# A DLRM tower on eight cores: a fifth looked-up chunk, and GpSimd making one-hots between its gathers

## The chip, the cores and the metric

The kernel runs on 8 cores of one Trainium2 chip, each core on its own 256 rows of a batch of 2048. The metric is the device time in microseconds (us) of the slowest core. No data passes between the cores.

## The reference

40 embedding tables of 32 columns are looked up by id, every pair of fields is joined by a weight matrix of its own, and the 780 results with 16 dense columns go through a small network. Cut to what matters:

```python
e = jnp.stack([tbl_0[ids[:, 0]], ..., tbl_39[ids[:, 39]]], axis=1)      # 2048 x 40 x 32
vi, vj = e[:, I_IDX, :], e[:, J_IDX, :]                                 # the 780 pairs i < j
z = jnp.einsum('bke,kef,bkf->bk', vi, W, vj)
h = jnp.concatenate([z, dense_ctx], axis=1)
h = jnp.maximum(h @ W_top1 + b_top1, 0.0)                               # 796 -> 512
h = jnp.maximum(h @ W_top2 + b_top2, 0.0)                               # 512 -> 256
y = h @ W_top3                                                          # 256 -> 1
```

Eleven tables have 1000 rows, nine have 1250; the other twenty have 12,500 or 125,000.

## The kernel before

Four fields make a chunk: 4 x 32 columns are the 128 partitions of `et[:, c, :]`, with the core's 256 batch rows along the free dimension. There are ten chunks, and they come to be in two ways.

**Looked-up ("hot") chunks.** Four chunks (`HOT_AT`, L30) hold fields with small tables. Their ids lie as int16 in every partition (`hot_ids`, a broadcast load of 256 KB a chunk, L426). A one-hot is a 128 x 1024 tile: for block k of 128 table rows, 1.0 where an id equals the row's number. VectorE makes it in one instruction (`compare`, L580), or ScalarE in two (`distance` L514, then `compare` L520); `ON_ACT` (L49) says which. TensorE multiplies the table rows by it and adds up over the 8 or 10 blocks (`look_up`, L653), and ScalarE takes the sum from PSUM into `et` (L528). That makes 8 + 8 + 10 + 10 = 36 lookups. The one-hots go round in `ONEHOT_SLOTS` = 10 slots.

**Gathered ("cold") chunks.** Six chunks are fetched by GpSimd with indirect DMAs, 8 to a chunk, 48 in all (L484), and VectorE turns a chunk around when its eight gathers have landed (`turn`, L592). Gathers 0 to 4 start at once, gathers 5 to 9 wait for lookups, and ahead of each of the other 38 GpSimd adds two tiles of 128 columns into a third that nobody reads (L483, the idle step). The last chunk, 9, is first needed by set 20.

**Sets.** The pair products are made in 25 sets of two groups. A set k is: `transform(k)` on TensorE (8 matmuls of weights by `et` into two of three PSUM slots, L676 and L680), two `products` on VectorE (128 x 1024, PSUM times `et`, L604), and `sum_products` on TensorE, which adds over partitions into `z_ps` (L697, L703). TensorE's order is written out in `work()` (L194): transform(k), the sums of set k - 1, the lookups of the set, then its parts; transform(k + 1) waits until the first product of set k is made (L667). Five sets (0, 3, 8, 15, 24) have a transform with longer matmuls in it ("own" sets below). Sets 0 to 5 also hold lookups 16 to 35 (`LOOKUPS_BESIDE`, L188).

**Parts.** The first layer of the network is added up in parts, as its z blocks come ready (`part`, L720): 12 parts of one or two matmuls (a block each) in three rounds, beside sets 6 to 9, 11 to 16 and 19 to 22 (`PART_AT`, L165). They use the PSUM bank `aux_ps`, which the lookups of chunks 1 to 3 have used before. ScalarE takes each part, and GpSimd adds rounds 1 and 2 to round 0 (L494).

**SyncE's queue** (L440 to L463) loads: the cold ids; ids and rows of chunks 0 and 1; ids 2, weights 0, rows 2, `pick`, weights 1, ids 3, rows 3, weights 2. Then it waits until the second cold chunk's gathers have landed (`gathered[1]`, L453) and loads weights 3 (448 KB), the first block of w1 (256 KB), b1, weights 4 (384 KB), the rest of w1 (1536 KB) and what is left. PE runs nine warm-up matmuls at the start (L733).

## Time and profile before

| | us |
|---|---|
| median of 3 runs | 118.29 (117.97 to 119.92) |
| the profiled execution | 117.41 |
| its slowest core (core 5), first to last instruction | 115.8 |
| the other seven cores | 107.9 to 112.2 |
| busy on core 5: TensorE, VectorE, ScalarE, GpSimd | 102.4, 81.6, 35.8, 73.4 |

The profile is one execution; all eight cores are recorded, and the page is that of the slowest. 1.6 us of the 117.41 lie outside that core's first and last instruction. A matmul in fp32 leaves two records, so eight matmuls count as 16. Starts are in us from the core's first instruction.

### The profile page before, as it was taken

To read this page: it belongs to the slowest core of one execution; us is meant where nothing else is said; L and a number is where in the kernel's file an instruction comes from. 1 tells how busy PE (TensorE), PEld (TensorE's weight loads), DVE (VectorE), ACT (ScalarE), POOL (GpSimd) and SP (SyncE) were. 2 spreads that over 40 slices of the span, in tenths; PEclk is the share of its full clock that TensorE was granted. 3 is DMA by queue.
4 is the path that set the end of the run, shared out by engine and by line. 5 is a ranking of instruction groups with operands and counts; after the bars stand their busy time and mean duration, and the time that the engine had idled before them with its cause. 6 is when DMAs were issued, how large, how long until landed. Compare 5 with 4: busy or idle time off the path is not lost.

```text
span 115.8 us, 2811 instructions; the slowest of 8 cores (107.9 to 115.8 us)
## 1 busy us (share of the span) xinstructions
PE 102.4 (88%) x1054; PEld 54.5 (47%) x1054; DVE 81.6 (71%) x93; ACT 35.8 (31%) x51; POOL 73.4 (63%) x99
## 2 busy tenths in 40 slices
PE   4968994989989997999989978998879999899991
PEld 3745752425544443443444434543426555445860
DVE  0339995198999985696997579588889877763510
ACT  4039954940479980210220110101021101101510
POOL 1377447898898988898888988889880222200000
PEclk9999999999999999999999999999999999999998
DMA  1999999401048999971100000000000000000000
GB/s 22 142 325 168 270 286 269 141 10 16 11 128 236 301 289 307 329 229 23 11 11 13 10 11 11 17 10 7 11 6 6 0 0 0 6 0 0 3 6 0
DMA packets 5189, 10.53 MB, mean 91 GB/s; under 512 B 1832, under 2 KB 2744, under 8 KB 5048
## 3 DMA queue, kind: packets, MB, share of 16 engines
q1 hardware_dynamic: 3464, 9.53, 29.1%
q0 software_dynamic: 1536, 0.79, 4.5%
q8 instruction: 9, 0.15, 0.5%
q10 hardware_dynamic: 176, 0.03, 0.2%
q14 instruction: 4, 0.03, 0.1%
HBM read 10.35 MB, written 0.00 MB: 89 GB/s over the span
## 4 chain that ended last, share of the span: by engine, by line
PE 73%; DVE 9%; issue 5%; DMA 5%; ACT 4%; SPq 0%; DVEq 0%; ACTq 0%
PE t_ps L680 23%; PE aux_ps L653 13%; PE z_ps L697 8%; DVE prod L604 7%; PE aux_ps L720 7%; PE z_ps L703 6%; DMA hot_ids_sb<-in_hot_ids 5%; PE t_ps L676 5%; PE t_ps L653 4%; PE t_ps L772 3%; PE t_ps L727 3%; ACT onehot L514 2%; ACT onehot L520 2%; DVE onehot L580 1%; PE aux_ps L727 1%
## 5 line engine op out<-in xcount | busy, mean ns | idle before, releaser
L604 DVE TENSOR_TENSOR prod<-t_ps,et 128x1024 f32<-128x1024 f32 x50 | 58.9, 1219 | 19.1 <-PE t_ps L680 17.6
L484 POOL DMA_INDIRECT rows<-in_tables,row_of x48 | 47.6, 993 | 14.5 <-issue 8.1
L680 PE MATMUL t_ps<-et,w 32*128 32x256 f32 x360 | 26.5, 402 | 3.5 <-DVE prod L604 2.9
L680 PEld LDWEIGHTS t_ps<-et,w 32*128 32x128 f32 x360 | 16.5, 184 | 14.3 <-issue 14.1
L580 DVE TENSOR_SCALAR onehot<-hot_ids_sb,numbers_sb 128x1024 f32<-128x1024 int16 (+1 forms) x25 | 17.8, 774 | 3.2 <-DMA hot_ids_sb<-in_hot_ids 3.2
L483 POOL TENSOR_TENSOR idle_to<-idle 128x128 f32<-128x128 f32 x38 | 19.5, 513 | 0.7
L653 PE MATMUL aux_ps<-onehot,hot_rows 128*32 128x256 f32 x212 | 17.5, 382 | 2.0 <-issue 0.8
L697 PE MATMUL z_ps<-prod,pick_sb 128*32 128x512 f32 x128 | 17.4, 603 | 0.0
L514 ACT ACTIVATE onehot<-hot_ids_sb,numbers_sb 128x1024 f32<-128x1024 int16 x11 | 12.5, 1141 | 5.4 <-DMA hot_ids_sb<-in_hot_ids 4.6
L653 PEld LDWEIGHTS aux_ps<-onehot,hot_rows 128*32 128x32 f32 x212 | 8.3, 109 | 11.1 <-issue 8.6
L720 PE MATMUL aux_ps<-z,w_sb 128*128 128x256 f32 x40 | 12.4, 415 | 0.0
L494 POOL TENSOR_TENSOR h_part<-h_part 128x256 f32<-128x256 f32 x8 | 5.7, 726 | 10.3 <-ACT h_part L528 10.3
L520 ACT ACTIVATE onehot<-onehot 128x1024 f32<-128x1024 f32 x11 | 11.6, 1058 | 0.9
L528 ACT ACTIVATE h_part<-aux_ps 128x256 f32<-128x256 f32 x8 | 3.1, 384 | 27.4 <-PE aux_ps L720 27.4
L720 PEld LDWEIGHTS aux_ps<-z,w_sb 128*128 128x128 f32 x40 | 6.4, 188 | 10.3 <-issue 10.0
L703 PE MATMUL z_ps<-prod,pick_sb 128*32 128x256 f32 x144 | 9.8, 386 | 0.0
L733 PE MATMUL t_ps<-z 128*128 128x256 f32 x18 | 6.2, 518 | 1.6 <-DVE z L611 1.6
L676 PE MATMUL t_ps<-et,w 64*128 64x256 f32 x40 | 5.7, 401 | 2.1 <-issue 1.6
L534 ACT ACTIVATE z<-z_ps 128x256 f32<-128x256 f32 (+1 forms) x5 | 2.3, 470 | 16.0 <-PE z_ps L703 9.1
L733 PEld LDWEIGHTS t_ps<-z 128*128 128x128 f32 x18 | 4.8, 273 | 2.6 <-issue 1.6
L703 PEld LDWEIGHTS z_ps<-prod,pick_sb 128*32 128x32 f32 x144 | 3.7, 109 | 4.7 <-issue 3.3
L653 PE MATMUL t_ps<-onehot,hot_rows 128*32 128x256 f32 x64 | 4.4, 382 | 1.4 <-DVE onehot L580 1.4
(30 smaller groups left out, 37.9 us busy)
## 6 DMA issues: line engine op xcount, KB each, us to landing
w_sb<-in_w SPq DMA_DIRECT2D x1, 1536.0 KB
hot_rows<-in_hot SPq DMA_DIRECT2D x2, 640.0 KB
hot_ids_sb<-in_hot_ids SPq DMA_DIRECT2D x4, 256.0 KB, 6.0
hot_rows<-in_hot SPq DMA_DIRECT2D x2, 512.0 KB
rows<-in_tables,row_of POOLq DMA_INDIRECT x48
w<-in_pairs SPq DMA_DIRECT2D x1, 704.0 KB
w<-in_pairs SPq DMA_DIRECT2D x2, 320.0 KB
w<-in_pairs SPq DMA_DIRECT2D x1, 576.0 KB
```

What stands on the lines that cost most here:

```text
L483: nc.gpsimd.tensor_tensor(idle_to[:, i - PACED_BY_LOOKUPS], idle[:, 0], idle[:, 1], ALU.add)
L484: nc.gpsimd.indirect_dma_start(rows[:, c, j, :], None, x["tables"], bass.IndirectOffsetOnAxis(ap=row_of[:, c, j:j + 1], axis=0),).then_inc ...
L514: nc.scalar.activation(to, hot_ids[:, c], ACT.Abs, bias=numbers[:, ROW_NUMBERS + k:ROW_NUMBERS + k + 1],).then_inc(distance_made, 1)
L520: nc.scalar.activation(to, to, ACT.Relu, bias=1.0, scale=-1.0).then_inc(onehot_made_act, 1)
L580: nc.vector.tensor_scalar(onehot[:, j % ONEHOT_SLOTS, first:PER, :], hot_ids[:, c, first:PER, :], numbers[:, k:k + 1], None, ALU.is_equal) ...
L604: nc.vector.tensor_tensor(prod[:, g % PROD_SLOTS].rearrange("p (b h) n -> p b (h n)", h=size), t_ps[g % T_SLOTS][:, :, :].rearrange("p b ( ...
L653: last = nc.tensor.matmul(bank_of(("look", c))[s * DIM:(s + 1) * DIM, 0:TB], hot_rows[:, j, s, :], onehot[:, j % ONEHOT_SLOTS, s, :], star ...
L676: last = nc.tensor.matmul(to, w[from_, at + n // 2, :], et[from_, chunk[1] + n // 2, :], start=True, stop=True, tile_position=(from_.start ...
L680: last = nc.tensor.matmul(to, w[from_, at, :], et[from_, chunk[1], :], start=True, stop=True, tile_position=(n * DIM, 0))
L697: last = nc.tensor.matmul(z_ps[tile * DIM:(tile + 1) * DIM, :], pick[:, SLOT[g], :], prod[:, g % PROD_SLOTS, 2 * v:2 * v + 2, :], start=(g ...
L703: last = nc.tensor.matmul(z_ps[u * DIM:(u + 1) * DIM, 0:TB], pick[:, SLOT[g], :], prod[:, g % PROD_SLOTS, u, :], start=(g == FIRST_OF[run] ...
L720: last = nc.tensor.matmul(aux_ps[:, 0:TB], w1[:, t, m * P:(m + 1) * P], z[:, t, :], start=(t == blocks[0]), stop=(t == blocks[-1]))
```

## The change

- **Chunk 7 is looked up** instead of gathered: 8 gathers and one turn fewer (40 and five), 10 lookups more (46), beside sets 6 to 11. `ON_ACT` has 13 entries for 11. SyncE loads ids 4 ahead of its wait, and 640 KB of rows 4 behind weights 3 and w1's early blocks.
- **Six one-hots on GpSimd** (28, 31, 33, 37, 40, 43), in three slots of their own, each in two halves of 512 columns, in place of the first twelve idle steps. The 18 idle steps left add 352 columns instead of 128. The other one-hots share 8 slots.
- **The ids of chunks 0 and 1** are no longer broadcast by a DMA: four partitions get them (8 KB), VectorE casts them, TensorE spreads them over all partitions with a matrix of ones, and VectorE and ScalarE copy them from PSUM. The load waits for a memset. Warm-ups are 3 and 3.
- **Parts**: two rounds for three. Round 0 now has three blocks to a part and runs beside sets 12 to 17, two blocks a set; w1's early load has three blocks (768 KB) for one.
- **Waits**: VectorE waits once a set, for both groups' transforms; TensorE waits for the first product of a set only through its next transform.
- The finds (row numbers) of cold chunks 2 and up move behind the first 16 lookups.

```diff
-HOT_AT = (0, 1, 3, 5)
+HOT_AT = (0, 1, 3, 5, 7)
...
-ON_ACT = [j in (4, 8, 13, 17, 20, 24, 27, 29, 31, 33, 35) for j in range(len(HOT_STEPS))]
+ON_ACT = [j in (4, 8, 13, 17, 20, 24, 27, 30, 34, 36, 39, 42, 45) for j in range(len(HOT_STEPS))]
+ON_POOL = (28, 31, 33, 37, 40, 43)
+POOL_SLOTS = 3
-ONEHOT_SLOTS = 10
+ONEHOT_SLOTS = 8
...
-WARM_UPS = 9
+WARM_UPS = (3, 3)
-PART_AT = (((6,), (7,), (8,), (9,)),
-           ((11, 11), (12, 12), (13, 14), (15, 16)),
+PART_AT = (((12, 12, 13), (13, 14, 14), (15, 15, 16), (16, 17, 17)),
            ((19, 19), (20, 20), (21, 21), (22, 22)))
-LOOKUPS_BESIDE = (6, 4, 2, 3, 3, 2)
+LOOKUPS_BESIDE = (6, 4, 2, 3, 3, 2, 2, 2, 1, 2, 2, 1)
-IDLE_COLUMNS = 128
+IDLE_SLOTS = 10
+IDLE_COLUMNS = 352
...
             sp.dma_start(cold_ids[:, :, :], x["cold_ids"]).then_inc(cold_ids_loaded, 16)
+            sp.wait_ge(cleared, 1)
+            sp.dma_start(first_ids[0:P:DIM, :, :], x["first_ids"]).then_inc(first_ids_loaded, 16)
             for h in range(2):
-                load_ids(h)
                 load_rows(h)
...
             load_w(2)
+            load_ids(4)
             sp.wait_ge(gathered[1], 16 * BLOCKS)
             load_w(3)
             sp.dma_start(w1[:, 0:EARLY_BLOCKS, :], x["w1"][:, 0:EARLY_BLOCKS, :]).then_inc(w1_loaded[0], 16)
             sp.dma_start(b1[:, :], x["b1"]).then_inc(w1_loaded[0], 16)
+            load_rows(4)
             load_w(4)
...
+            def half_onehot(n, half):
+                j = ON_POOL[n]
+                c, k = HOT_STEPS[j]
+                if half == 0:
+                    pool.wait_ge(numbers_loaded, 16)
+                    pool.wait_ge(hot_ids_loaded[c], 16)
+                    if last_in_slot(j) is not None:
+                        pool.wait_ge(onehot_used, last_in_slot(j) + 1)
+                fields = slice(2 * half, 2 * half + 2)
+                nc.gpsimd.tensor_scalar(onehot[:, SLOT_OF[j], fields, :], hot_ids[:, c, fields, :], numbers[:, k:k + 1],
+                                        None, ALU.is_equal).then_inc(onehot_made_pool, 1)
...
-                dve.wait_ge(t_ready, g + 1)
+                    dve.wait_ge(t_ready, g + 2)
...
+            nc.vector.memset(first_ids[:, :, :], 0).then_inc(cleared, 1)
             nc.vector.memset(z[:, 0, :], 0.0).then_inc(warm_up_made, 1)
+            nc.vector.memset(ones[:, :], 1.0).then_inc(ones_made, 1)
...
+            find(0)
+            dve.wait_ge(cleared, 1)
+            dve.wait_ge(first_ids_loaded, 16)
+            nc.vector.tensor_copy(first_ids_f[:, :, :], first_ids[:, :, :]).then_inc(first_ids_cast, 1)
+            find(1)
+            dve.wait_ge(ids_spread, 1)
+            nc.vector.tensor_copy(hot_ids[:, 0, 0:2, :], t_ps[0][:, :, 0:TB]).then_inc(spread_taken_dve, 1)
...
-                pe.wait_ge(prod_made, g + 1)
+                if g % 2 or g >= NG - 2:
+
+                    pe.wait_ge(prod_made, g + 1)
...
+            def spread_ids(h):
+                for s in range(PER):
+                    rows_of = slice(s * DIM, (s + 1) * DIM)
+                    last = nc.tensor.matmul(spread_bank(h, s), ones[rows_of, :],
+                                            first_ids_f[rows_of, h, :], start=True, stop=True,
+                                            tile_position=(s * DIM, 0))
+                last.then_inc(ids_spread, 1)
```

## Rows read from the trace of the kernel before

**Rows 1.** Head of the page

```profile
span 115.8 us, 2811 instructions; the slowest of 8 cores (107.9 to 115.8 us)
```

**Rows 2.** Page of core 5, the chain that ended last, by engine

```profile
PE 73%; DVE 9%; issue 5%; DMA 5%; ACT 4%; SPq 0%; DVEq 0%; ACTq 0%
```

**Rows 3.** Core 1, timeline of VectorE: start, us, what, count [idle before]

```profile
6.34 11.62 DVE L580 TENSOR_SCALAR onehot<-hot_ids_sb,numbers_sb 128x1024 f32<-128x1024 int16 x17 [2.08 <-DMA hot_ids_sb<-in_hot_ids]
18.97 2.36 DVE L604 TENSOR_TENSOR prod<-t_ps,et 128x1024 f32<-128x1024 f32 x2 [1.01 <-PE t_ps L680]
...
40.54 2.36 DVE L604 TENSOR_TENSOR prod<-t_ps,et 128x1024 f32<-128x1024 f32 x2 [0.58 <-PE t_ps L680]
43.24 2.35 DVE L604 TENSOR_TENSOR prod<-t_ps,et 128x1024 f32<-128x1024 f32 x2 [0.34 <-PE t_ps L680]
46.58 2.36 DVE L604 TENSOR_TENSOR prod<-t_ps,et 128x1024 f32<-128x1024 f32 x2 [0.98 <-PE t_ps L680]
...
52.07 2.35 DVE L604 TENSOR_TENSOR prod<-t_ps,et 128x1024 f32<-128x1024 f32 x2 [0.26 <-PE t_ps L680]
54.68 2.36 DVE L604 TENSOR_TENSOR prod<-t_ps,et 128x1024 f32<-128x1024 f32 x2 [0.26 <-PE t_ps L680]
...
57.86 2.36 DVE L604 TENSOR_TENSOR prod<-t_ps,et 128x1024 f32<-128x1024 f32 x2 [0.31 <-PE t_ps L680]
...
82.08 0.45 DVE L592 STREAM_TRANSPOSE et<-rows 128x256 f32<-128x256 f32 x1 [1.98 <-DMA rows<-in_tables,row_of]
```

**Rows 4.** Core 1, timeline of TensorE, sums and lookups of set 5, set 6 up to its part

```profile
37.43 1.07 PE L697 MATMUL z_ps<-prod,pick_sb 128*32 128x512 f32 x8
...
39.29 1.15 PE L680 MATMUL t_ps<-et,w 32*128 32x256 f32 x16
40.37 1.07 PE L697 MATMUL z_ps<-prod,pick_sb 128*32 128x512 f32 x8
41.36 0.70 PE L720 MATMUL aux_ps<-z,w_sb 128*128 128x256 f32 x2
```

**Rows 5.** Core 5, timeline of VectorE

```profile
7.62 11.40 DVE L580 TENSOR_SCALAR onehot<-hot_ids_sb,numbers_sb 128x1024 f32<-128x1024 int16 x17 [3.24 <-DMA hot_ids_sb<-in_hot_ids]
22.80 2.36 DVE L604 TENSOR_TENSOR prod<-t_ps,et 128x1024 f32<-128x1024 f32 x2 [3.77 <-PE t_ps L680]
...
30.07 1.16 DVE L580 TENSOR_SCALAR onehot<-hot_ids_sb,numbers_sb 128x1024 f32<-128x1024 int16 x1
...
37.97 0.74 DVE L580 TENSOR_SCALAR onehot<-hot_ids_sb,numbers_sb 128x1024 f32<-128x1024 int16 x1
```

**Rows 6.** Core 5, groups of instructions of GpSimd by form: count, busy, mean ns

```profile
L483 POOL TENSOR_TENSOR idle_to<-idle 128x128 f32<-128x128 f32 x38 | 19.5, 513 | 0.7
L494 POOL TENSOR_TENSOR h_part<-h_part 128x256 f32<-128x256 f32 x8 | 5.7, 726 | 10.3 <-ACT h_part L528 10.3
L471 POOL MEMSET idle<- 128x256 f32 x1 | 0.3, 311 | 0.4 <-POOLq L787 0.4
```

**Rows 7.** Core 1, timeline of GpSimd: the first idle step and the last gather

```profile
18.21 0.46 POOL L483 TENSOR_TENSOR idle_to<-idle 128x128 f32<-128x128 f32 x1
...
79.60 0.96 POOL L484 DMA_INDIRECT rows<-in_tables,row_of  x1 [0.16 <-issue]
```

**Rows 8.** Core 3, timeline of SyncE's queue from weights 3 on

```profile
33.59 0.33 SPq L436 DMA_DIRECT2D w<-in_pairs  x1
...
35.05 0.43 SPq L436 DMA_DIRECT2D w<-in_pairs  x1
35.53 0.43 SPq L458 DMA_DIRECT2D w_sb<-in_w  x1
```

**Rows 9.** Core 3, DMA issues: KB each, us from issue to landing

```profile
w_sb<-in_w SPq DMA_DIRECT2D x1, 1536.0 KB, 12.1
...
w<-in_pairs SPq DMA_DIRECT2D x1, 384.0 KB, 7.3
```

**Rows 10.** Core 3, timeline of VectorE: the first product

```profile
22.30 2.36 DVE L604 TENSOR_TENSOR prod<-t_ps,et 128x1024 f32<-128x1024 f32 x2 [2.12 <-PE t_ps L680]
```

More of the change, by code:

```diff
@@ L47, with last_in_slot @@
 BLOCKS_BEFORE = [sum(ROW_BLOCKS[:c]) for c in range(HOT + 1)]
+SPREAD = 2
 HOT_STEPS = [(c, k) for c in range(HOT) for k in range(ROW_BLOCKS[c])]
-ON_ACT = [j in (4, 8, 13, 17, 20, 24, 27, 29, 31, 33, 35) for j in range(len(HOT_STEPS))]
+ON_ACT = [j in (4, 8, 13, 17, 20, 24, 27, 30, 34, 36, 39, 42, 45) for j in range(len(HOT_STEPS))]
+ON_POOL = (28, 31, 33, 37, 40, 43)
+POOL_SLOTS = 3
+POOL_FROM = 0
 ROW_NUMBERS = max(ROW_BLOCKS)
-ONEHOT_SLOTS = 10
+ONEHOT_SLOTS = 8
+SHARED = [j for j in range(len(HOT_STEPS)) if j not in ON_POOL]
+SLOT_OF = {j: n % ONEHOT_SLOTS for n, j in enumerate(SHARED)}
+SLOT_OF |= {j: ONEHOT_SLOTS + n % POOL_SLOTS for n, j in enumerate(ON_POOL)}
 def onehots_by(j, by_act):
-    return sum(ON_ACT[x] == by_act for x in range(j + 1))
+    return sum(ON_ACT[x] == by_act for x in SHARED if x <= j)
+def last_in_slot(j):
+    return max((x for x in SLOT_OF if x < j and SLOT_OF[x] == SLOT_OF[j]), default=None)
 OWN_LEFTS = ((None, 0, 1, 0), (2, 3, 3, None))
@@ L197, in one_hot @@
         return [("distance", j)] * (ON_ACT[j] and j != LATE_ON_ACT) + [("compare", j)]
-    plan = [("find", n) for n in range(COLD)]
+    plan = []
     for j in range(FIRST_LOOKUPS):
         plan += one_hot(j) + [("lookup", j)]
+        if j == FIRST_LOOKUPS - 1:
+            plan += [("find", n) for n in range(2, COLD)]
         if j == LAST_FIRST_ON_ACT:
@@ L336, in dlrm_tower_kernel @@
         numbers = sb("numbers_sb", [P, 2 * ROW_NUMBERS + COLD])
+        first_ids = sb("first_ids_sb", [P, SPREAD, TB], INT32)
+        first_ids_f = sb("first_ids_f", [P, SPREAD, TB])
+        ones = sb("ones", [P, P])
         cold_ids = sb("cold_ids_sb", [P, COLD, BLOCKS], INT32)
@@ L617, in _ @@
                     find(step[1])
-                elif kind == "compare" and not ON_ACT[step[1]]:
+                elif kind == "compare" and not ON_ACT[step[1]] and step[1] not in ON_POOL:
                     compare(step[1])
@@ L728, in rest, with warm_up @@
                                         start=(t == REST_FROM[m]), stop=(t == Z_BLOCKS - 1))
-            pe.wait_ge(warm_up_made, 1)
-            for _ in range(WARM_UPS):
-                nc.tensor.matmul(t_ps[T_SLOTS - 1][:, 0, 0:TB], z[:, 0, 0:P], z[:, 0, :], start=True, stop=True)
+            def warm_up(times, to):
+                for _ in range(times):
+                    nc.tensor.matmul(to[:, 0:TB], z[:, 0, 0:P], z[:, 0, :], start=True, stop=True)
+            def spread_ids(h):
[5 more added lines that the diff above has]
+                last.then_inc(ids_spread, 1)
+            pe.wait_ge(warm_up_made, 1)
+            warm_up(WARM_UPS[0], aux_ps)
+            pe.wait_ge(ones_made, 1)
+            pe.wait_ge(first_ids_cast, 1)
+            for h in range(SPREAD):
+                spread_ids(h)
+            pe.wait_ge(spread_taken_dve, 1)
+            warm_up(WARM_UPS[1], t_ps[0][:, 1, :])
             for step in PLAN:
```

74 lines of the change are left out of this document (56 added, 18 removed).

## The prediction

> **What bounds the kernel now.** I read the head of the page and the spans first. Core 5 ended last at 115.8 us and the quickest, core 1, at 107.9 with the same work [rows 1], so I keep two questions apart: what one core needs, and what makes the last one late. The chain that ended last is 73% TensorE and 9% VectorE [rows 2]. Its TensorE share falls into 25 sets, so the sets are what must be read.
>
> On core 1 a set that carries nothing besides its products repeats after 2.61 us (52.07 to 54.68) [rows 3]. That is a loop between two engines: a product of about 1.2 us, the transform of 1.1 us that may start only then, and the handovers. VectorE sits idle 0.26 us in it. A set whose transform is an own one, 0.6 us longer, can't be under 3.25 us by the same loop. TensorE's own need is transform 1.08 plus sums 0.99 = 2.07 us (starts 39.29, 40.37, 41.36) [rows 4]. So 0.54 us of TensorE work per set is free and everything beyond it is paid. With one block of a part the set lasts 2.70 us (40.54 to 43.24), so the block takes 0.63; with an own transform behind it 3.34 (to 46.58) [rows 3, 4]. Sums and two lookups last 1.86 us (37.43 to 39.29), so the two lookups cost 0.87 beyond the sums' 0.99. Two blocks make a set of 3.13 us or a little more, as 54.68 to 57.86, 3.18 us with a turn beside them [rows 3]. On VectorE two products take 2.27 us, a turn with its handover 0.60 and a compare 0.66: seventeen compares and what lay between them filled 11.62 us. Sets 8 and 9 together last 5.49 us (46.58 to 52.07), 2.88 with the turn and 2.61; later sets repeat these five lengths.
>
> The second bound is the gathers. On core 1 the turn of the last chunk started at 82.08 after VectorE had waited 1.98 us for the landing [rows 3]; the first idle step stood at 18.21, the last gather at 79.60 [rows 7]. With T0 for the first product (18.97 on core 1), the last chunk came at T0 + 63.1, and VectorE stood ready at T0 + 61.1. Core 5 is so late that it never waits there.
>
> **The sum, on core 5, against its own 117.41 us.** That execution was 0.88 below the median of 118.29, so a difference from it is put on the median.
>
> (a) Start: -3.0. Two broadcasts of 256 KB leave the queue. One-hots began at 7.62 on core 5 and 6.34 on core 1 [rows 3, 5]; both were waiting for these ids. The new way is a small load, a cast, four matmuls and two copies on each path; I estimate 6.3. From one-hots to T0 core 1 took 12.6 us and core 5 15.2. The least gain is 7.62 - 6.3 = 1.3. The most is that core 5 also gets core 1's 12.6: 3.9. T0 then lies between 18.9 and 21.5. I take 3.0, since table rows that land sooner are the plain difference between the two. ScalarE's copies delay its first distances by some 2 us, which the later table rows cover; with that cover gone, under 1 us.
>
> (b) Sets 3 to 5: -0.5. VectorE makes one compare there less and ScalarE's four one-hots 29, 31, 33, 35 become 30 and 34. TensorE is nearly the bound in these sets, so the gain is 0 to 1.5, on a core where it waits for ScalarE.
>
> (c) The ten lookups, against the sets of core 1: set 6 from 2.70 to 3.0 (2.07 + 0.87, with a compare), set 7 (own transform next) from 3.33 to 3.56, set 8 from 2.88 to 3.53 (a compare ahead of the turn: 2.27 + 0.66 + 0.60), sets 9 and 10 from 2.61 to 2.94 each. Together +1.84.
>
> (d) Set 11 loses two blocks and a turn: 3.18 to 2.61, -0.57.
>
> (e) The moved parts: the same twelve blocks, but no longer under the free 0.54 us of twelve different sets. Set 12 stays. Sets 13 and 14 (2.70 and 3.33) gain 0.43 each, set 15 (2.88, with a turn) 0.25, sets 16 and 17 (2.61) 0.52 each: +2.15. Together (c) to (e) are +3.4; if TensorE could smooth everything it would be +1.7.
>
> (f) GpSimd's halves. No row shows this operation. The nearest: an add of 128 columns takes 0.46 us undisturbed, one of 256 columns 0.73, so 2.05 ns a column and 0.2 fixed; 512 would take 1.26. A memset of 256 columns takes 0.31 [rows 6, 7], so without reading 512 take about 0.5. A half reads one narrow operand, the add two wide ones: I take h = 0.9, between them, with 0.5 and 1.3 as ends. The idle step of 352 columns comes to 0.92. From the first idle step to the last gather's end it was 62.35 us on core 1 [rows 7]; now it is 12 x (1.12 + h) + 18 x 2.04 = 50.2 + 12h = 61.0, plus up to 1 us where GpSimd waits for ids 3 at its first half, and up to 1 us at the seventh, whose slot frees only at lookup 28. Landing takes some 1.5 us more, and the first step stands 0.8 before T0: the last chunk is there at T0 + 50.9 + 12h without stalls, at about T0 + 62 to 64 with h = 0.9, and VectorE reaches it at T0 + 61.1 + 3.4 = 64.5. So the wait of 1.98 us goes on undisturbed cores, and gives them back what (c) to (e) cost; on core 5, which had no such wait, its value is 0. From h = 1.13 the gathers are late again.
>
> (g) Collisions. The same compare took 0.74 us at 37.97 and 1.16 at 30.07, and GpSimd's adds have a mean of 513 ns against 460 undisturbed [rows 5, 6, 7]. GpSimd now computes 0.9 us in each 2.0 instead of 0.47 in 1.6. Some nine compares fall in that stretch: +0.3, between 0 and 1.5.
>
> The Trainium skill, "SBUF — State Buffer", section "Who interferes with whom", says that a VectorE `tensor_scalar` in a two-port mode and a GpSimd operation exclude each other for a whole instruction. If every one of the nine compares met a half, each would pay up to 0.9 us, about 8 us in all; the rows show collisions as the exception, and I stay with the rows. The skill's "GPSIMD Engine Reference", section 3.1, puts a body of one or two operations at 1.03 cycles of 1.2 GHz per element, which is an estimate of 0.44 us for 512 columns before dispatch; with it the gathers would be done 3 us sooner, which changes nothing once VectorE is the later one.
>
> (h) Fewer waits: -0.5, between -1.5 and +0.3. 25 on VectorE and some 24 on TensorE go. The two halves of a transform end almost together, so waiting for both costs little.
>
> (i) The fifth table. The wait for `gathered[1]` ends six halves later: 6 x (0.9 - 0.47) = +2.6 us. Rows 4 end 1858 KB behind weights 3. On core 3 weights 3 were issued at 33.59; 1090 KB had landed at 35.05 + 7.3 = 42.35 and 2626 KB at 35.53 + 12.1 = 47.6 [rows 8, 9]. Between them 1858 KB stand at 45.0, or 11.4 us after the issue. Relative to core 3's T0 of 22.30 [rows 10] that is T0 + 22.7, and T0 + 25.3 with the later wait. Lookup 36 comes at T0 + 22.4 on core 1 (41.36) [rows 4]. A core like core 3 would stall 2.9 us, but the seven other cores had 3.6 us or more in hand on core 5 (112.2 against 115.8). Core 5 is slower through its sets, so it asks for the table later; its landings are not shown. I take 0 for it, with 0 and 5 as ends.
>
> Sum: -3.0 - 0.5 + 1.84 - 0.57 + 2.15 + 0.3 - 0.5 = -0.3 us. From 117.41 that is 117.1; on the median of 118.29, **118.0 us**. The tail from set 18 on doesn't change.
>
> **The rivals.**
>
> *The start decides* (faster). Core 5 takes core 1's whole start (-3.9), (b) is -1.5, (h) -1.0 and (g) 0: the sum is -3.9 - 1.5 + 3.42 - 1.0 = -3.0, so 115.3 on the median. For it: core 3 also had its first product 3.3 us after core 1 [rows 3, 10]. Against: core 5 is late in sets without any load as well, and those losses remain.
>
> *The fifth table comes late* (slower). TensorE executes in order, so lookup 36 holds up the transform of set 7 and VectorE behind it, until rows 4 are there. On the core that ends last this costs 2.9 us or, with h at 1.26, 5.0 (2.1 more). With (a) at 1.3 it gives -0.3 + 1.7 + 2.9 = +4.3, 122.6; with (a) as taken, +2.6, 120.9. It decides from a stall of 2.7 us. For it: 768 KB of w1, needed six sets later, stand ahead of the table. Against: 512 KB less is loaded before.
>
> *The halves are slow* (slower). If one takes 1.8 us, the last chunk lands at T0 + 50.9 + 21.6 = 72.5 against 64.5, a wait of 8 us on every core. Core 1's remainder from the turn to the end was 25.8 us, so T0 = 19.5 gives 117.8 + 1.6 outside = 119.4, and 120.3 on the median; more than that from h = 1.85. The row at 1.26 for a costlier operation speaks against it.
>
> **How the numbers follow.** The forecast, sums nearly cancelling, 0.45; its own range is 116 to 120.6. The start decides: 0.28. The table late: 0.18. The halves slow: 0.09. A difference of about 2% is what a measurement of this kernel can tell; the bounds are 115.9 and 120.7. The first rival is the faster case, 0.28, and the two others the slower, 0.27. The range for 8 in 10 takes in both sides: 114.0 to 122.0.
>
> **What would show it.** In the profile after: one-hots starting near 6.3 us on all cores, and T0 spread under 2 us; halves of 0.9 us and gathers 2.04 apart; sets 13 and 16 at 3.13 us, sets 9 and 10 at 2.94; no wait for a landing ahead of the turn for set 20; lookup 36 straight behind the sums. Wrong would be: T0 above 21.5, a TensorE gap ahead of lookup 36 on the slowest core, halves over 1.3 us, or a turn that waits for gathers.

## The result, and the profile after

The changed kernel took 131.42 us (median of 4 runs, 130.96 to 133.19), the kernel before 119.11 in the same comparison (117.97 to 123.05). The ratio is 1.113, with a 95% interval of 1.104 to 1.121: 11% slower. A median here is over all executions of a kernel, and a ratio only over its quicker ones, because in some executions one or more cores need a few per cent longer. The forecast was 118.0, with a range of 114.0 to 122.0, and the likeliest slower case, at 120.9 to 122.6, was also far below what came.

The head of the page of the changed kernel: the span, the granted clock in 40 slices, and the chain that ended last, by engine.

```profile
span 131.5 us, 2967 instructions; the slowest of 8 cores (125.4 to 131.5 us)
...
PEclk9999999999999558999975799999999999999999
...
PE 50%; issue 23%; ACT 9%; DVE 9%; DMA 4%; another core or an unknown queue 2%; ACTq 0%; DVEq 0%; POOLq 0%; SPq 0%
```

Two things differ from [rows 1, 2]. TensorE's share of the chain fell from 73% to 50%, so the loop of sets is no longer what fills the time. And the cores, 107.9 to 115.8 before, now lie at 125.4 to 131.5: all of them lost, from 11.5 us (core 5) to 23.6 (core 1). So I read one ordinary core, core 4 (128.1 us, before 111.6). Its VectorE, the timeline: start, duration, operation, and in brackets the idle time before it and what ended it.

```profile
8.06 8.77 DVE L657 TENSOR_SCALAR onehot<-hot_ids_sb,numbers_sb 128x1024 f32<-128x1024 int16 x13 [0.18 <-DVE hot_ids_sb L700]
...
20.21 2.35 DVE L681 TENSOR_TENSOR prod<-t_ps,et 128x1024 f32<-128x1024 f32 x2 [0.32 <-PE t_ps L770]
...
34.17 0.87 DVE L657 TENSOR_SCALAR onehot<-hot_ids_sb,numbers_sb 128x1024 f32<-128x1024 int16 x1
39.35 0.45 DVE L669 STREAM_TRANSPOSE et<-rows 128x256 f32<-128x256 f32 x1 [4.31 <-DMA rows<-in_tables,row_of]
...
63.12 0.45 DVE L669 STREAM_TRANSPOSE et<-rows 128x256 f32<-128x256 f32 x1 [2.44 <-DMA rows<-in_tables,row_of]
```

The two turns that wait for gathered rows stand ahead of sets 4 and 9. On core 1 of before the turn of set 4 came without any wait, and of its six turns only the last chunk's waited, 1.98 us at 82.08 [rows 3]:

```profile
33.59 0.44 DVE L592 STREAM_TRANSPOSE et<-rows 128x256 f32<-128x256 f32 x1
```

That last wait is gone, as forecast, but not for the forecast's reason: VectorE now comes to this turn some 81 us behind its first product (101.53 on core 4), where 64.5 had been worked out, so that even late rows are there before it. Two new waits stand much earlier, in places where I had not looked. What paces the gathers is GpSimd. Here is its timeline on core 4, and its groups by form (count, busy time, mean ns):

```profile
28.85 1.59 POOL L522 TENSOR_SCALAR onehot<-hot_ids_sb,numbers_sb 128x512 f32<-128x512 int16 x1
30.61 1.03 POOL L544 DMA_INDIRECT rows<-in_tables,row_of  x1 [0.17 <-issue]
31.68 1.59 POOL L522 TENSOR_SCALAR onehot<-hot_ids_sb,numbers_sb 128x512 f32<-128x512 int16 x1
```

```profile
L522 POOL TENSOR_SCALAR onehot<-hot_ids_sb,numbers_sb 128x512 f32<-128x512 int16 x12 | 20.4, 1702 | 0.4
L542 POOL TENSOR_TENSOR idle_to<-idle 128x352 f32<-128x352 f32 x18 | 17.1, 948 | 0.3
```

A half takes 1.59 us in its shortest runs (1.56 alone, in the probe below) and 1.70 on the mean; h had been taken as 0.9, with 1.3 as its upper end. Gathers stand 2.83 us apart where I had 2.02 and the kernel before 1.6. What a late turn then does shows on TensorE of the same core:

```profile
33.95 1.15 PE L770 MATMUL t_ps<-et,w 32*128 32x256 f32 x16
...
41.34 2.09 PE L770 MATMUL t_ps<-et,w 32*128 32x256 f32 x16 [3.95 <-DVE prod L681]
43.36 1.94 PE L789 MATMUL z_ps<-prod,pick_sb 128*32 128x512 f32 x8
...
51.74 1.07 PE L743 MATMUL aux_ps<-onehot,hot_rows 128*32 128x256 f32 x16 [2.44 <-DMA hot_rows<-in_hot]
...
78.93 0.70 PE L812 MATMUL aux_ps<-z,w_sb 128*128 128x256 f32 x2
80.45 0.67 PE L812 MATMUL aux_ps<-z,w_sb 128*128 128x256 f32 x2 [0.82 <-ACT h_part L601]
```

Three more losses stand there. After 3.95 us without work the same transform takes 2.09 us instead of 1.15 and the sums 1.94 instead of 1.06, which is the 1.2 GHz level instead of 2.4; the digits 5 in the row of the granted clock above show the same on core 1. At 51.74 lookup 36 waits 2.44 us for the fifth table. At 80.45, in set 13, the first block of a part waits 0.82 us for ScalarE to empty the one bank of the parts. The table is late because its load stands behind the wait for the same gathers; SyncE's timeline on core 4 (weights 3, and further down the table) gives 39.32 for a wait that ended at 33.59 before, on core 3, the one core whose row stands in [rows 8]:

```profile
39.32 0.33 SPq L474 DMA_DIRECT2D w<-in_pairs  x1
...
40.64 0.57 SPq L468 DMA_DIRECT2D hot_rows<-in_hot  x1
```

### The profile page after: what moved, and what is told of

Read it like the earlier page. It is cut to its first block, busy times and chain, and to the rows that moved or that the text cites. A ratio compares the mean times of both kernels' runs of the same rounds, so it can differ in the third digit from the quotient of the medians.

```text
span 131.5 us, 2967 instructions; the slowest of 8 cores (125.4 to 131.5 us)
## 1 busy us (share of the span) xinstructions
PE 108.1 (82%) x1144; PEld 57.2 (44%) x1144; DVE 86.5 (66%) x97; ACT 40.4 (31%) x56; POOL 82.9 (63%) x79
## 4 chain that ended last, share of the span: by engine, by line
PE 50%; issue 23%; ACT 9%; DVE 9%; DMA 4%; another core or an unknown queue 2%; ACTq 0%; DVEq 0%; POOLq 0%; SPq 0%
PE t_ps L770 13%; PE aux_ps L812 7%; PE z_ps L789 6%; PE aux_ps L743 6%; PE z_ps L795 5%; ACT onehot L587 5%; DVE prod L681 5%; PE t_ps L766 3%; PE t_ps L883 3%; DMA first_ids_sb<-in_first_ids 3%; ACT onehot L593 2%; PE t_ps L819 2%; PE t_ps L743 2%; DMA rows<-in_tables,row_of 2%
## 5 line engine op out<-in xcount | busy, mean ns | idle before, releaser
L544 POOL DMA_INDIRECT rows<-in_tables,row_of x40 | 41.6, 1041 | 14.5 <-issue 6.2
L743 PE MATMUL aux_ps<-onehot,hot_rows 128*32 128x256 f32 x292 | 20.7, 408 | 3.0 <-DMA hot_rows<-in_hot 2.0
L657 DVE TENSOR_SCALAR onehot<-hot_ids_sb,numbers_sb 128x1024 f32<-128x1024 int16 (+1 forms) x27 | 21.5, 845 | 0.3 <-DVE hot_ids_sb L700 0.2
L522 POOL TENSOR_SCALAR onehot<-hot_ids_sb,numbers_sb 128x512 f32<-128x512 int16 x12 | 20.5, 1710 | 0.4
L789 PE MATMUL z_ps<-prod,pick_sb 128*32 128x512 f32 x128 | 18.9, 661 | 0.0
L743 PEld LDWEIGHTS aux_ps<-onehot,hot_rows 128*32 128x32 f32 x292 | 10.7, 117 | 16.0 <-issue 12.9
L542 POOL TENSOR_TENSOR idle_to<-idle 128x352 f32<-128x352 f32 x18 | 17.0, 944 | 0.4
L587 ACT ACTIVATE onehot<-hot_ids_sb,numbers_sb 128x1024 f32<-128x1024 int16 x13 | 14.8, 1140 | 2.0 <-PE t_ps L743 1.4
L554 POOL TENSOR_TENSOR h_part<-h_part 128x256 f32<-128x256 f32 x4 | 2.9, 727 | 16.4 <-ACT h_part L601 16.4
L669 DVE STREAM_TRANSPOSE et<-rows 128x256 f32<-128x256 f32 x5 | 2.2, 438 | 6.9 <-DMA rows<-in_tables,row_of 6.9
L766 PEld LDWEIGHTS t_ps<-et,w 64*128 64x128 f32 x40 | 3.7, 186 | 5.4 <-issue 5.3
```

The costliest lines, as they stand in the source:

```text
L522: nc.gpsimd.tensor_scalar(onehot[:, SLOT_OF[j], fields, :], hot_ids[:, c, fields, :], numbers[:, k:k + 1], None, ALU.is_equal).then_inc(on ...
L542: nc.gpsimd.tensor_tensor(idle_to[:, m % IDLE_SLOTS], idle[:, 0], idle[:, 1], ALU.add).then_inc(idled, 1)
L544: nc.gpsimd.indirect_dma_start(rows[:, c, j, :], None, x["tables"], bass.IndirectOffsetOnAxis(ap=row_of[:, c, j:j + 1], axis=0),).then_inc ...
L587: nc.scalar.activation(to, hot_ids[:, c], ACT.Abs, bias=numbers[:, ROW_NUMBERS + k:ROW_NUMBERS + k + 1],).then_inc(distance_made, 1)
L657: nc.vector.tensor_scalar(onehot[:, SLOT_OF[j], first:PER, :], hot_ids[:, c, first:PER, :], numbers[:, k:k + 1], None, ALU.is_equal).then_ ...
L743: last = nc.tensor.matmul(bank_of(("look", c))[s * DIM:(s + 1) * DIM, 0:TB], hot_rows[:, j, s, :], onehot[:, SLOT_OF[j], s, :], start=(k = ...
```

## The experiments

**Is it the halves, and is it their length?** The first kernel takes the halves off GpSimd; the second puts idle steps of their length there.

```diff
-ON_ACT = (... 27, 30, 34, 36, 39, 42, 45)
-ON_POOL = (28, 31, 33, 37, 40, 43)
+ON_ACT = (... 27, 29, 31, 33, 36, 38, 40, 42, 43, 45)
+ON_POOL = ()
```

> The changed kernel with none of the one-hots on GpSimd: VectorE and ScalarE make all of them (three each of the six), and GpSimd has thirty idle steps of 352 columns again. Theory A (a half takes 1.6 to 1.7 us where 0.9 was forecast, so the gathers come at a pitch of 2.8 to 3.2 us instead of 2.0, and everything late hangs on that): the waits for a landing ahead of set 4's turn (4.2 us) and set 9's (2.4 to 3.4 us), the TensorE stretches at half clock behind them and the stall at the fifth table go; 131 becomes 117 to 120 us. Theory B (the fifth chunk's lookups, the moved parts and the spread ids cost this time by themselves): it stays over 126 us. Theory C (only the first wait matters, the rest is the parts): 122 to 126.

Measured: 123.13 us, against 119.22 of the kernel before beside it (ratio 1.045, 1.020 to 1.070). That is 8.3 us less than with the halves. The stretches at half clock are all but gone (of the 40 slices of the slowest core one shows a 5, and six of the eight cores have none) and so is the wait ahead of set 4. But 123.1 is above theory A's 117 to 120, and inside the 122 to 126 of theory C, which gave the rest to the parts. A wait ahead of set 9 was left on four cores (core 0):

```profile
55.97 0.45 DVE L669 STREAM_TRANSPOSE et<-rows 128x256 f32<-128x256 f32 x1 [1.61 <-DMA rows<-in_tables,row_of]
```

```diff
+cols = 680 if m < 12 else 352
-gpsimd.tensor_tensor(idle_to[..], idle[:, 0], idle[:, 1], add)
+gpsimd.tensor_tensor(idle_to[.., 0:cols], idle[:, 0, 0:cols], idle[:, 1, 0:cols], add)
```

> As the run without halves, but the first twelve idle steps are adds of 680 columns, about 1.6 us each, as long as a half one-hot, and need nothing of anyone. Theory A (the length of the step between two gathers is what costs): both waits for landings, the half clock and the table stall are back, 129 to 133 us. Theory D (what costs is that GpSimd writes what TensorE reads: its waits for ids and slots, and a one-hot that is ready late): it stays near the run without halves, under 121 us.

Measured: 130.76 us. Core 1, GpSimd by form and VectorE's turn for set 9:

```profile
L544 POOL TENSOR_TENSOR idle_to<-idle 128x680 f32<-128x680 f32 x12 | 19.8, 1648 | 0.2
```

```profile
60.68 0.45 DVE L671 STREAM_TRANSPOSE et<-rows 128x256 f32<-128x256 f32 x1 [2.33 <-DMA rows<-in_tables,row_of]
```

Steps of 1.65 us that make nothing bring back 7.6 of the 8.3 us. So steps of this length cost this time without any one-hot, and its ids, slots or readiness aren't needed for it. But not all of it comes back in the same place, and half of theory A's forecast fell: the wait ahead of set 4 stayed away on every core, since VectorE, with three more one-hots to make and long adds beside them, took 23.4 us for sets 0 to 4 on core 1, against 20.9 with steps of 352 columns, and came as late as the rows. The wait ahead of set 9 came back on seven of the eight cores, and so did the half clock and the stall at the table (set 6 lasted 4.2 us on core 1 and 7.4 on core 0, against 2.9). Sets 0 to 4, where the compares lie, are thus 2.5 of the 5.1 us by which core 1's span grew. That near-equal total is therefore two costs of long steps together, late gathers and slower compares, and not a second measurement of the first alone.

**What does a half cost by itself?** The kernel before, with operations behind the end of GpSimd's work; they leave its result as it is.

```diff
+for ids, cols in ((narrow, 256), (narrow, 512), (narrow, 1024), (wide, 256), (wide, 512), (wide, 1024)):
+    gpsimd.tensor_scalar(probe_to[:, 0:cols], ids[:, 0:cols], numbers[:, 0:1], None, is_equal)
+gpsimd.tensor_tensor(probe_to[:, 0:512], wide[:, 0:512], wide[:, 512:1024], add)
```

> The kernel before, with seven extra operations at the very end of GpSimd's work, one after another and with nothing of VectorE's one-hots beside them: a compare of ids with a number per partition over 256, 512 and 1024 columns from int16, the same from float32, and an add of 512 float32 columns. Theory A (the half is a dear operation by itself): 512 columns from int16 take 1.5 to 1.6 us, and the cost goes with the columns, 0.8 and 3.1 us. If it is the narrow type that makes it dear, float32 takes under 1.3 us, what I took as the upper bound from the adds. If the 1.59 us in the changed kernel was contention, all forms are near 0.9 us here. The add of 512 columns should take 1.26 us by the line through the adds of 128 and 256 columns.

GpSimd's timeline on core 1:

```profile
95.08 0.94 POOL L507 TENSOR_SCALAR probe_to<-hot_ids_sb,numbers_sb 128x256 f32<-128x256 int16 x1 [0.18 <-POOL ids_wide L502]
96.19 1.56 POOL L507 TENSOR_SCALAR probe_to<-hot_ids_sb,numbers_sb 128x512 f32<-128x512 int16 x1 [0.17 <-POOL probe_to L507]
97.91 2.84 POOL L507 TENSOR_SCALAR probe_to<-hot_ids_sb,numbers_sb 128x1024 f32<-128x1024 int16 x1 [0.17 <-POOL probe_to L507]
...
102.01 1.56 POOL L507 TENSOR_SCALAR probe_to<-ids_wide,numbers_sb 128x512 f32<-128x512 f32 x1 [0.17 <-POOL probe_to L507]
...
106.72 1.27 POOL L510 TENSOR_TENSOR probe_to<-ids_wide 128x512 f32<-128x512 f32 x1
```

A compare costs 2.5 ns a column and 0.3 us; the type of the ids does nothing. The add of 512 columns takes 1.27 us, where the line through the smaller adds had given 1.26. So the line was right and the operation on it was the wrong one: a compare with one tensor to read is 0.3 us dearer than an add with two. With nothing of VectorE's one-hots beside it the half takes 1.56 us, so contention isn't what made it long. By the rule of the Trainium skill's "GPSIMD Engine Reference", section 3.1, as the prediction used it (1.03 cycles of 1.2 GHz per element), a column would be 0.86 ns; the rows show three times that, and the measurement decides.

**The halves alone.** Six halves went into a kernel with the change's start (the start-alone run below), four chunks, and parts and idle steps as before. The other one-hots share 8 slots in it, where the start-alone run has 10.

```diff
-ON_ACT = (... 27, 29, 31, 33, 35)
-ON_POOL = ()
+ON_ACT = (... 27, 30, 34)
+ON_POOL = (28, 31, 33)
```

> The start-alone kernel (four chunks, parts and idle steps of 128 columns as before) with the halves added: GpSimd makes the one-hots 28, 31 and 33 in six halves, in place of the first six idle steps. Theory A: each half adds 1.1 us to the pitch, the second gathered chunk lands 6.6 us later, and the turn of set 4 waits some 3 to 4 us for it where it had 0 to 2 us in hand; SyncE's loads behind the same wait come later too; TensorE's clock falls behind it. 3 to 6 us above the start-alone run, 122 to 125.5. Rival (the halves only hurt together with the fifth chunk): under 121.

Measured: 122.35 us (4 runs, 122.22 to 123.81), ratio 1.027 (1.010 to 1.043). The start-alone run had 119.73 (117.81 to 121.88, on another chip), so six halves cost about 2.6 us, a little less than theory A asked, but by its mechanism: the turn of set 4 on core 4 waits as long as in the changed kernel. That core's span grew by 5.4 us, from 111.2 to 116.6, for a wait of 4.2; the chip's time grew by less, since its late cores were late already.

```profile
39.03 0.45 DVE L668 STREAM_TRANSPOSE et<-rows 128x256 f32<-128x256 f32 x1 [4.20 <-DMA rows<-in_tables,row_of]
```

**The loads behind the wait.**

```diff
-sp.wait_ge(gathered[1], 16 * BLOCKS)
+sp.wait_ge(gathered[0], 16 * BLOCKS)
```

> The changed kernel with SyncE's wait in front of weights 3, w1 and the fifth table on the first gathered chunk instead of the second. The loads then start 5 to 8 us sooner. If the table's lateness (TensorE waits 2.4 us for it at lookup 36 on core 4) costs by itself: 2 to 3 us less, 128.5 to 129.5. If it only stands behind the wait for the second chunk's rows: no change, 131. If the loads then compete with the gathers, which are late already: slower, 132 to 134, with a longer wait ahead of set 4's turn.

Measured: 129.64 us, 1.8 us less than the changed kernel, a little short of the first case, and not for its reason alone. The loads and the gathers compete, as the third case said, though the time did not follow it (core 0; the other cores wait 5.1 to 9.0 us):

```profile
44.87 0.45 DVE L669 STREAM_TRANSPOSE et<-rows 128x256 f32<-128x256 f32 x1 [9.07 <-DMA rows<-in_tables,row_of]
```

The last gather of this chunk had been issued by 38.4, so its rows took over 6 us to land beside loads of some 300 GB/s, where core 4 of the changed kernel, with the queue empty, needed 1.7. Against that, the wait ahead of set 9 went on every core, and the sum was a gain. So SyncE's wait keeps the loads off the gathers, but holding them back until the second chunk has landed was, with late gathers, the dearer choice of the two.

**Is the hand-over within a set what the parts lost?**

```diff
-((12, 12, 13), (13, 14, 14), (15, 15, 16), (16, 17, 17))
+((12, 12, 12), (13, 13, 13), (16, 16, 16), (17, 17, 17))
```

> The changed kernel with the first twelve blocks laid three to a set (12, 13, 16, 17) so that no part ends and another begins in one set. Theory E (in sets 13 and 16 TensorE waits 0.8 us for ScalarE to empty the bank of the part that just ended, and each of these sets lasts 4.2 us instead of 3.13): the bank waits go; a set of three blocks should last 3.7 us (2.07 + 3 x 0.54 to 0.63), sets 14 and 15 fall to 2.6 to 3.3; together 0.5 to 2 us less, 129 to 130.5 us. Rival: the third block in a set costs as much as the bank wait did, no change (131), or 1 us more.

Measured: 130.27 us. TensorE on core 1 runs a whole part in 1.56 us without a wait:

```profile
73.01 1.56 PE L812 MATMUL aux_ps<-z,w_sb 128*128 128x256 f32 x6
```

Sets 12 to 17 last 20.3 us instead of 21.6 on that core: 1.3 us for the parts, within what was expected.

**The start alone** (no halves, four chunks, the other settings as before; the merged waits and the moved finds of the change stay in).

```diff
 HOT_AT = (0, 1, 3, 5)
 ON_POOL = ()
 IDLE_COLUMNS = 128
 PART_AT = (((6,), (7,), (8,), (9,)), ((11, 11), (12, 12), (13, 14), (15, 16)), ...)
```

> The change's start and merged waits alone: the spread ids, the later finds and the fewer waits, with four looked-up chunks and the parts, the one-hots and the idle steps of 128 columns as they were before. The prediction's terms (a) and (h) say 3.5 us less than the kernel before on the slowest core. Theory F (the one-hots start no sooner, at 7.2 to 8.1 us, because the small load takes 3.4 us to land and the cast, the matmuls and the copies stand behind it): within 1.5 us of the kernel before, 118 to 120.5 us.

Measured: 119.73 us (4 runs, 117.81 to 121.88) against 120.78 of before (13 runs, 117.85 to 122.79): nothing that can be told from no change, theory F. One-hots began at 7.46 on core 1 and 7.97 on core 5, where they began at 6.34 and 7.62 before [rows 3, 5]. Over the eight cores they lie at 7.28 to 8.07 instead of 6.34 to 8.82: the new start evens them out, and its chain of small load, cast, matmuls and copies takes as long as the broadcasts did on the mean (7.6 and 7.8). A plain set lasts 2.67 us here and 2.61 before.

**Down to a pitch that has slack.** From the run without halves on, one thing at a time.

```diff
-IDLE_COLUMNS = 352
+IDLE_COLUMNS = 128
```

> The run without halves with idle steps of 128 columns, as before, instead of 352, so that gathers stand 1.6 us apart instead of 2.04. Theory A extended (what was left of the lateness in the run without halves, a wait of 1.4 to 1.6 us ahead of set 9's turn, is the same cause at a smaller size, and the compares of sets 0 to 5 lose to the long adds): the wait goes, sets 0 to 3 get 0.5 to 1 us shorter together, 2.5 to 4 us less than 123.1, 119 to 120.5. Rival (what is left is the fifth chunk and the parts): 122.5 to 123.

Measured: 121.69 us, ratio to before 1.018 (0.999 to 1.037). No turn ahead of set 9 waits any more. It is less than I expected, since TensorE, no longer late, now comes to the fifth table before it has landed: on core 0 set 6 lasted 7.25 us.

```diff
-((12, 12, 13), (13, 14, 14), (15, 15, 16), (16, 17, 17))
+((12, 12, 13), (14, 14, 15), (16, 16, 17), (18, 18, 18))
```

> The run with the short idle steps and, besides, the first twelve blocks of the parts laid so that no part ends and begins in one set, and over seven sets instead of six: 12, 12, 13; 14, 14, 15; 16, 16, 17; 18, 18, 18. Theory E (a hand-over of the bank within a set costs 1.06 us, twice): sets 12 to 18 last 22 us instead of 23.9 plus 2.7, which is 1.5 to 2.5 us less than the run before in this call, 117 to 118.5.

Measured: 120.20 us (10 runs, 117.17 to 121.44), 1.5 less. Then the table ahead of w1, with the waits as they were:

```diff
 load_w(3)
+load_rows(4)
 sp.dma_start(w1[:, 0:EARLY_BLOCKS, :], ...)
-load_rows(4)
```

> The run with parts over seven sets (e11), and the load of the fifth table moved ahead of the 768 KB of w1 that stood before it in SyncE's queue. In e11 TensorE waited for this table at lookup 36 on several cores, so that set 6 lasted 3.2 to 7.8 us. Theory G (the table's lateness is a loss of its own): set 6 falls to 2.9 to 3.1 us on all cores, the quick cores end near 110, and the time falls by 0.5 to 3 us to 117.5 to 119.5, because the slow cores wait less than the quick ones. Rival (the table is late by its start behind the second chunk's landing, not by its place): no change.

Lookup 36 on core 4, first in the run before this edit, then in the run with it:

```profile
46.48 1.55 PE L743 MATMUL aux_ps<-onehot,hot_rows 128*32 128x256 f32 x16 [3.52 <-DMA hot_rows<-in_hot]
```

```profile
42.88 1.07 PE L743 MATMUL aux_ps<-onehot,hot_rows 128*32 128x256 f32 x16 [0.77 <-ACT onehot L593]
```

The stall is gone on every core, as theory G says, though set 6 lasts 3.2 to 3.9 us and not 2.9 to 3.1, and cores 4 to 7 end at 111 to 113. (The run before was on another chip. There cores 0 to 3 ended at 112 to 115 and cores 4 to 7 were the late ones, at 114 to 119.) But the median is 120.27 us, no change: core 3 ends at 116 to 121 in all ten runs. Half of the expectation fell. The waits apart again:

```diff
-dve.wait_ge(t_ready, g + 2)     # once a set
+dve.wait_ge(t_ready, g + 1)     # for each product
```

> The run before in this call (e12) with the two merged waits undone: each product waits for its own half of the transform, and each half of the sums for its own product. The prediction's term (h) says 0.5 us is lost by this. The start-alone run says otherwise: plain sets lasted 2.67 there and 2.61 before, so undoing it should bring plain sets back to 2.61 and win 0.06 us in each of some ten sets, 0.5 to 1 us in all, which is near what can be resolved.

Measured: 119.85 us, ratio 0.990 (0.966 to 1.013). The time doesn't tell it from the run before; the last set is 3.25 us again instead of 3.31.

**What makes one core late?**

```diff
-IDLE_COLUMNS = 128    # in the kernel before
+IDLE_COLUMNS = 64
```

> The kernel before with idle steps of 64 columns instead of 128 between its gathers, 0.33 us instead of 0.46, so 30 of them end 3.9 us sooner. On the undisturbed cores the wait of 1.98 us ahead of the last chunk's turn should go, and these cores end near 106; the slowest core of before had no such wait. If the slowest core decides: no change, 117 to 119. If the pace of the gathers binds the slowest too: 116 to 117.

Measured: 157.14 us (6 runs, 153.29 to 158.89). Both guesses fell. In the profiled run cores 5 and 6 reached 106.5 and 107.0, as I had worked out, but cores 0 to 3 ended at 127 to 153. The stretches of the run, on core 3 and then on core 5 (stretch, its length, then busy us and number of instructions of PE, PEld, DVE, ACT and POOL, granted clock, DMA share, GB/s):

```profile
20.00:40.00 20.00, 16.17 (x123) 6.62 (x123) 8.43 (x10) 5.52 (x6) 17.49 (x26) 0.98 0.32 62
40.00:60.00 20.00, 16.08 (x66) 6.24 (x64) 4.18 (x4) 3.48 (x5) 17.70 (x27) 0.59 0.68 219
60.00:80.00 20.00, 15.90 (x61) 4.78 (x54) 3.88 (x4) 7.87 (x8) 17.57 (x27) 0.67 0.08 11
80.00:100.00 20.00, 18.88 (x199) 9.02 (x199) 16.80 (x16) 2.88 (x6) 0.00 (x0) 1.00 0.01 2
```

```profile
40.00:60.00 20.00, 19.54 (x184) 8.81 (x180) 17.09 (x16) 3.10 (x7) 17.52 (x28) 1.00 0.50 136
```

TensorE of core 3 gets through 61 to 66 matmuls in 20 us where core 5 does 184, and is back to 199 in the stretch in which GpSimd has issued its last gather (at 78.92). Core 3 is the worst; in the same two stretches core 1 does 83 and 68, core 2 118 and 77, core 0 167 and 115. The loads aren't it: from 60 to 80 they move 11 GB/s. All six runs are of this sort, cores 0 to 3 late (127 to 157 us) and 4 to 7 not (106 to 113), so the closer gathers hold TensorE up on four of the cores. How, the trace shows only in part. Part of it are gaps that no event in the profile ends, 10 us of them on core 3 between 20 and 100; but TensorE also counts as busy for 16 of 20 us with a third of the matmuls, at a mean granted clock of 0.59 and 0.67.

It isn't unknown to the kernel before: in two of its 19 executions beside the last four kernels of this study cores 2 and 3 ended at 121 to 127 and the time was 127.5 and 128.9 us. And the late core of the run with the waits apart (core 3, 120.4 us) has such gaps too, 4.7 us of them between 20 and 100, where cores 4 and 5 (111.5 and 111.3) have none. Its longest, on TensorE:

```profile
56.07 1.15 PE L770 MATMUL t_ps<-et,w 32*128 32x256 f32 x16 [3.15 <-issue]
```

```diff
-IDLE_COLUMNS = 128    # in the run with the waits apart
+IDLE_COLUMNS = 192
```

> The run with waits apart (e13: no halves, parts over seven sets, table ahead, waits apart) with idle steps of 192 columns, 0.59 us instead of 0.46, so gathers stand 1.73 us apart. Theory H (gathers too close together hold up TensorE on some cores, by gaps that no event in the profile ends): the slowest core comes closer to the others, 114 to 116.5 where it was 116 to 120, and the quick cores stay at 111 to 113; 116 to 118.5 us on the whole. Rival (the slow core is slow for another reason): 119 to 120.

Measured: **117.17 us** (10 runs, 116.02 to 119.09), ratio to before 0.988 (0.981 to 0.995), the lowest median of this study: some 1% under the kernel before and 11% under the changed one. Theory H's figures came. But the run with the waits apart, on another chip, had a ratio of 0.990, so the ratios don't tell the two apart. What changed is the late core: in these ten runs the slowest core ends at 114 to 117 us, in the four of the run before at 116 to 120, and no core of the profiled run has more than 0.8 us of gaps without an event between 20 and 100. The spans of cores 1 and 6, the slowest and the quickest of that profiled run, with their clocks:

```profile
core 1: 115.6 us, clock 0.985
...
core 6: 111.7 us, clock 0.999
```

With 256 columns:

> The same with 256 columns, 0.73 us, gathers 1.87 us apart. Theory H: cores within 3 us of each other; no wait for a landing at set 4's or set 9's turn yet (with 352 columns, 2.04 apart, set 9's was 1.4 to 1.6 us, and fourteen steps at 0.17 less are 2.4 us sooner); the compares of sets 0 to 5 cost 1 us more. 116 to 119 us. If the pace only costs: 120.5 or more.

Measured: 117.53 us, ratio 1.000 (0.997 to 1.004), and the cores within 1.1 us of each other in the profiled run (114.2 to 115.3; 2.1 to 4.1 in the others), which is theory H. My working of the slack was off: a wait ahead of set 9 is there (core 1).

```profile
55.67 0.45 DVE L669 STREAM_TRANSPOSE et<-rows 128x256 f32<-128x256 f32 x1 [1.53 <-DMA rows<-in_tables,row_of]
```

```diff
-gpsimd.tensor_tensor(idle_to[..], idle[:, 0], idle[:, 1], add)    # 256 columns
+gpsimd.memset(idle_to[..], 0.0)                                    # 760 columns
```

> The same pace as with 256 columns, but the idle step is a memset of 760 columns, about 0.73 us, which only writes. If VectorE's compares in sets 0 to 5 lose because GpSimd reads beside them: sets 0 and 2 fall to 4.7 and 3.6 us where the adds leave 5.0 to 5.4 and 4.1 to 4.6, 1 to 2 us less than the run with adds. If any access of GpSimd costs them, writes too: no difference.

Measured: 119.54 us, ratio 1.015 (1.008 to 1.022), 2 us worse than with adds, neither of the two cases. The steps are as long (0.75 us on the mean, the adds 0.80), and the 29 full compares of VectorE on core 5 take 940 ns on the mean instead of 809, first with memsets, then with adds:

```profile
L656 DVE TENSOR_SCALAR onehot<-hot_ids_sb,numbers_sb 128x1024 f32<-128x1024 int16 x29 | 25.9, 940 | 0.2 <-DVE hot_ids_sb L699 0.2
```

```profile
L657 DVE TENSOR_SCALAR onehot<-hot_ids_sb,numbers_sb 128x1024 f32<-128x1024 int16 x29 | 22.1, 809 | 0.2 <-DVE hot_ids_sb L700 0.2
```

Core 5 shows the largest difference. Over the eight cores the means are 918 and 854 ns, 64 ns for each of 29 compares, which is 1.9 us. So 760 columns written disturb a compare more than 512 read and 256 written in the same time; it isn't the reading alone.

And the kernel before with `IDLE_COLUMNS = 192`:

> The kernel before with idle steps of 192 columns, gathers 1.73 us apart instead of 1.6. Theory H: the slowest core gets quicker by some us (115.8 towards 113), while the wait ahead of the last chunk's turn grows from 1.98 to 5.9 us on the quick cores, so that these end near 112: 114.5 to 118 us on the whole. Rival (pace only costs): 3 to 4 us slower than before on every core, 121 to 123.

Measured: 120.93 us, ratio 1.024 (1.015 to 1.033), the rival of theory H. Of the six turns on core 5, the last four wait now; those at 60.34, 74.23 and 88.22 us did so for 1.56, 2.23 and 3.19 us. With 48 gathers there is no slack for a wider pitch; with 40 there is.

## Why the prediction was wrong

The same core in the changed kernel and in the run with the table ahead (halves off, 128 columns, parts spread, table ahead), as the times from one set's first product to the next one's, worked out from VectorE's timelines of core 4:

```
set                    3     5     6     8     9    10    13    16
changed kernel      8.07  4.90  5.57  6.12  3.62  4.95  4.19  4.20
with these four     3.54  2.92  3.72  3.54  2.93  2.73  2.70  2.97
```

The turns' waits are sets 3 and 8, 4.53 + 2.58 = 7.1 us. The granted clock after them is sets 5, 9 and 10, 1.98 + 0.69 + 2.22 = 4.9 us. The table is set 6, 1.9 us. The parts are sets 13 and 16 and small terms in 15, 17 and 18, 2.5 us. With 0.5 for T0 these are the 16.7 us between the two spans, 128.1 and 111.4, to 0.1. The chip's medians are only 11 us apart, since the run with these four has its slowest core further behind core 4 (118.7 us against 111.4) than the changed kernel has (131.5 against 128.1). The four edits are taken from the changed kernel together here, and that each share belongs to its cause is read from where in the timeline it lies.

(f) **is the step that failed**, twice. Its size: "I take h = 0.9, between them, with 0.5 and 1.3 as ends" measured 1.59 undisturbed and 1.70 on the mean. The upper end was the line for adds, called "a costlier operation" because it reads two wide operands, and the probe shows the compare to be the costlier one. And its place: I asked only whether the last chunk, some 62 to 64 us behind T0, would still be in time. The waits came at the turns of sets 4 and 9, for which VectorE was ready 15 and 40 us behind T0. On core 4 the six halves ahead of the first took 10.9 us. With h = 0.9 they take 5.4 and the turn waits for nothing, but with my own end of 1.3 they take 7.8, three us less than 10.9, and a wait of 1.2 us would already have been there: a look at each turn would have shown it. The rival "the halves are slow", given 0.09, asked for 1.8 us and put 8 us of waiting at the last chunk; with 1.7 the price was 12, at two other places, and the last chunk didn't wait.

**Not in the sum at all:** what an idle TensorE costs afterwards. The stretch from 40 to 60 us on core 4 has a mean granted clock of 0.83, before it had 1.00. The prediction priced a wait at its own length; here 7.1 us of waits cost another 4.9. The second wait shows what the first did: after 3.08 us without work the transform at 65.11 takes 2.09 us and the sums behind it 1.94.

(i) was taken as 0 on the ground that core 5 would come late; with h = 1.7 the wait it hangs on ended later, and TensorE stood 2.44 us at lookup 36 on core 4, 2.01 on core 1, which ended last, and 1.59 on core 5. The rival had 2.9 to 5.0, so its place was right and its size too large. The run with short idle steps shows that it doesn't need the halves: with the gathers in time TensorE comes sooner, and stood 3.6 us there on core 0.

(c) and (d) were right where nothing else disturbs: in the run with the table ahead sets 7, 8 and 9 lasted 3.57, 3.54 and 2.93 us against 3.56, 3.53 and 2.94 forecast. Set 10 was 2.73 and not 2.94. Set 6 was 3.72 and not 3.0, because ScalarE's one-hot came 0.77 us late, and set 11 was 2.82 (2.67 in the changed kernel) and not 2.61. (e) held in the changed kernel for sets 14, 15 and 17 (3.77, 3.13 and 3.13 against 3.76, 3.13 and 3.13), and failed in sets 13 and 16: 4.2 us instead of 3.13. Two parts meet there, and I had counted the blocks but not the one bank between them: +2.1 us more.

(a) took 3.0, and the start-alone run's time shows nothing of it. One-hots began at 8.06 on core 4 and 8.07 on core 5 instead of 6.3: the load alone landed at 5.1, and a cast, four matmuls and a copy of 0.6 to 0.8 us each followed in line. T0 on core 5 was 20.58 in the changed kernel, inside the forecast's 18.9 to 21.5, but 23.33 in the start-alone run, against 22.80 before, so one execution of one core says little. Over the eight cores the mean T0 was 21.3 in the changed kernel, 20.7 in the start-alone run and 21.6 before: 0.4 to 0.9 us and not 3.0, with a spread of 3.6 us in the changed kernel where under 2 was forecast. (h) had the wrong sign: a merged wait ends with the later half, and a plain set lasted 2.67 instead of 2.61. (b) can't be read under the waits, and wasn't tried alone. (g) was +0.3; set 0 alone lasted 5.24 on core 4, against 4.85 there before and 4.68 on core 1, and its three compares beside the halves took 2.45 us, before 2.04. The rule of the Trainium skill's "SBUF — State Buffer", section "Who interferes with whom", which I had set aside, would have a compare in a two-port mode that comes behind a GpSimd operation wait for the whole of it. The run with memsets goes some way towards it, with a compare of 1.80 us on core 5 where the median there is 0.75; beside the adds the mean over the eight cores was 780, 840 and 854 ns with 128, 192 and 256 columns, so the rows lie between.

What stays open: what stops TensorE on some cores when gathers come 1.47 us apart, and whether the lag of one core at 1.6 us is the same thing in small. Three things fit it: the late core has the same gaps without an event, they shrink with the pitch, and so does the lag (the slowest core's span from 116 to 120 us to 114 to 117). It isn't proven: these runs are from two chips, and in the kernel before core 4 has 2.0 us of such gaps between 20 and 100 and ends at 111.6, while core 5 has 1.3 and ends at 115.8.

## What to carry to other kernels

Work put into the gaps of a paced stream is free only where nothing awaits the stream: a longer step can be paid at every place where the stream is awaited, and each of them must be looked at, the earliest above all, not only the last. When no row shows an operation, bound its cost by a form that can be dearer, not by what should be cheaper: GpSimd's compare took 0.3 us more than the add that had been its ceiling. And the price of a wait includes what the clock and everything queued behind the same semaphore lose after it: on core 4, 7 us of waits became 14.
